# Forming the high and low parts of four experts' weights on GpSimd instead of VectorE in a causal attention and mixture-of-experts kernel

## The chip, the cores and the metric

The kernel runs on the 8 cores of one Trainium2 chip. Every core takes one of the 8 sequences and runs the same program; the cores do not talk to each other. The metric is the device time in microseconds (us) of the slowest core. Engine names are those of the profile: PE is TensorE (PEld its weight loads), DVE is VectorE, ACT is ScalarE, POOL is GpSimd, SP is SyncE, which issues DMAs.

## The reference

For each sequence of 1024 tokens of width 256 a causal attention with 16 heads of 16 is followed by a feed-forward layer of 16 routed experts, 8 of them chosen for each token, and one shared expert:

```python
x = x + layernorm(attention(layernorm(x), W1, b1, W2, b2))
x = x + layernorm(ffn(layernorm(x), ...))

# attention: y = x @ W1 + b1; softmax(mask(q k^T / 4)) v for each head; @ W2 + b2
# ffn:
scores = sigmoid(x @ gate_w.T)
inds = top_k(scores + expert_bias, 8)
combine = one_hot(inds) weighted by scores / their sum * 2.826
h = silu(x @ w_gate[e].T) * (x @ w_up[e].T)          # every expert e
y = sum_e combine[e] * (h @ w_down[e].T) + shared expert
```

All is float32. The kernel multiplies in a faster format (fp32r) that keeps fewer bits, so each operand is split into a high part and a low part (what the high part leaves over), and each product is the sum of three: high by high, high by low, low by high.

## The kernel before

**Stages.** The first 40 us or so project the tokens to queries, keys and values. Then comes the attention, until about 218 us of the profiled execution, and then the experts: 17 of them (the shared one is w = 0) by two tiles of 512 tokens.

**The attention** works through 8 halves n = 0 to 7 (`HALVES`); a half is a group of 4 heads by a tile of 512 queries. For each half, PE first computes all scores once ("first"), from which DVE takes the row maxima (line 883); the maxima are transposed by PE, negated by DVE, and written by 4 small DMAs of POOL's queue into rows of `q_stack` (`place_maxima`, line 510). PE then computes the scores again with the maxima subtracted ("second"), ACT takes their exponentials (line 1015), and PE multiplies these with the values (line 1220). The end of a half is a chain across the engines:

- ACT copies the result out of PSUM (`collect`, line 1031);
- POOL's queue gathers the row sums with a DMA (`gather_sums`, line 655);
- DVE inverts them (`invert`, line 796);
- POOL splits the inverses into three bf16 parts (`split_inverse`, lines 645 and 648; the step is called "parts");
- SP issues three DMAs that lay the parts out by head (`spread_parts`, line 575);
- PE spreads them over the partitions with one small matmul (`spread_inverses`, line 1143; the step is called "norm");
- DVE scales the result (`scale`, line 800), ACT rounds it to the high part (line 1001), and POOL forms the low part (`low`, line 659).

While the second tile of queries is attended to, the first tile goes through the output projection, its layer norms (`root` and "x1norm" on POOL, `residual` on DVE, line 771) and the routing.

**One order for all engines.** `attention_schedule()` writes out one list of steps, `ATTENTION`. Each engine walks through this list and does what it has to do for each step, in that order, waiting on semaphores. Nothing overtakes anything on an engine: if PE stands at a "norm" whose DMAs are not there, all later scores stand behind it. A half's later steps are put into the list at fixed distances after its last "values" step.

**The weights.** An expert's three matrices (a = 0, 1, 2; 128 partitions by 512 each) are loaded into one of two staging buffers (`w_stage`), and split into `wh` and `wl`, which lie over the rows of `k_stack`. Keys are still in `k_stack` during the attention, so the split of an expert waits until the halves that read its part of `k_stack` are through (`s_pv`). The splits of experts 0 to 3 are steps of `ATTENTION`, `("split", w, a)`, and DVE did them (lines 783 to 791: a copy, line 788, and a subtraction, line 790). Those of experts 4 to 16 are done by POOL in the expert stage (lines 662 to 673: a product with one, line 668, and a subtraction, line 672). SP loads the next expert into a staging buffer when the last of three subtractions of its former content is done (`s_el`).

**Where the steps stand.** The plan puts the 12 split steps into three stretches of the list. In the list, among the steps that concern POOL:

- expert 0: maxima of half 4, **split(0,0)**, gather(2), **split(0,1)**, **split(0,2)**, low(1), parts(2); then, further on, norm(2) on PE;
- expert 1: root(0), **split(1,0)**, gather(5), **split(1,1)**, x1norm(0), **split(1,2)**, parts(5), maxima of half 7; then norm(5) on PE;
- experts 2 and 3: low(5), **split(2,0)**, gather(6), **split(2,1)**, **split(2,2)**, **split(3,0)**, parts(6), **split(3,1)**, **split(3,2)**, gather(7), low(6); norm(6) on PE comes last in `ATTENTION`, after all scores and values.

Of the kernel before, what the change touches and what calls it, by code (L numbers as in the profile page):

```python
# [7 lines left out]
ALU = mybir.AluOpType  # L8
ACT = mybir.ActivationFunctionType
AX = mybir.AxisListType  # L10
F32 = mybir.dt.float32
# [6 lines left out]
P = 128  # L18
EPS = 1e-5
S, D, H, DH = 1024, 256, 16, 16  # L20
TILE = 512
NT = S // TILE
SUB = TILE // P
KC = D // P
NBLK = S // P
HG = 4
# [20 lines left out]
WBUF = 4  # L47
STAGES = 2
# [5 lines left out]
HALVES = [(0, 0), (0, 1)] + [(g, qh) for qh in range(NT) for g in range(1, NG)]  # L54
# [5 lines left out]
def keys(qh):  # L60

    return SUB * (qh + 1)


def key_count(n, j=0):

    return sum(keys(qh) for _, qh in HALVES[:n]) + j
# [196 lines left out]
def after(eng, sem, n):  # L264

    if n > 0:
        eng.wait_ge(sem, n)
# [62 lines left out]
def build(nc, x_in, w1_in, b1c_in, b1v_in, w2_in, gate_in, ebias_in, w_in, ident_in, masks_in,  # L330
# [4 lines left out]
    with ExitStack() as es:  # L335
        def sb(name, shape, dt=F32):
            return es.enter_context(nc.sbuf_tensor(name, shape, dt))

        def sem(name):
            return es.enter_context(nc.semaphore(name))  # L340
# [13 lines left out]
        es_ = [stage[:, i].rearrange("p (a c n) -> p a c n", a=3, c=KC) for i in range(STAGES)]  # L354
# [10 lines left out]
        def attn(part, g, t):  # L365

            return qk[part][:, g, t * TILE:(t + 1) * TILE] if g < 2 else (xh, xl)[part][:, t, g - 2]
# [8 lines left out]
        wh, wl = weights[:, :, 0], weights[:, :, 1]  # L376
# [26 lines left out]
        one = sb("one", [P, 1])  # L403
# [51 lines left out]
        s_s, s_exp, s_pv, s_on = sem("second_scores"), sem("exped"), sem("values"), sem("attn_raw_done")  # L455
# [6 lines left out]
        s_es = [sem(f"expert_w_loaded{i}") for i in range(STAGES)]  # L462
        s_eh, s_el = sem("expert_w_hi"), sem("expert_w_lo")
        s_gu, s_th, s_g, s_h, s_hh, s_hl = (sem(n) for n in (
            "hidden_products", "tanh", "gated", "hidden", "hidden_hi", "hidden_lo"))
        s_yp, s_acc, s_ob, s_out = sem("y_products"), sem("accumulated"), sem("out_done"), sem("out_stored")
# [6 lines left out]
        last_use = {w: max(n for n, (w_, _) in enumerate(ORDER) if w_ == w) for w in range(NW)}  # L473
# [12 lines left out]
        def fills(g):  # L486


            for par in range(2):
                own = slice(par * BAND + BAND // 2, (par + 1) * BAND)  # L490
                other = slice((1 - par) * BAND, (2 - par) * BAND)
                of = slice(g * HG + par, (g + 1) * HG, 2)
                yield ks[own, of], 1.0
                yield ks[other, of], 0.0
                yield qs[own, :, g * PAIRS:(g + 1) * PAIRS], 0.0
# [18 lines left out]
        with nc.Block() as block:  # L514
# [93 lines left out]
            @block.gpsimd  # L608
            def _(pool):
                pool.memset(one[:], 1.0).then_inc(s_set, 1)  # L610
                pool.memset(exponent[:], -0.5).then_inc(s_set, 1)
                pool.memset(vs[:], 1.0).then_inc(s_vones, 1)
                pool.wait_ge(s_vones, 1)

                pool.wait_ge(s_set, 2)
                filled = 0

                def fill(count):

                    nonlocal filled  # L620
                    for _ in range(count):
                        g, i = divmod(filled, FILLS)
                        if (g, i) == (NG - 2, 0):
                            pool.wait_ge(s_pl, NT * PLACES)
                        dst, value = list(fills(g + 1))[i]
                        after(pool, s_fill, filled)
                        pool.memset(dst.bitcast(F32), value).then_inc(s_fill, 1)
                        filled += 1
                    pool.wait_ge(s_fill, filled)

                fill(1)
                n_x.root(pool, 0)
                pool.wait_ge(n_x.shift, 1)
                fill(3)
                n_x.root(pool, 1)
                pool.wait_ge(n_x.shift, NT)
                fill(FILLS * (NG - 1) - filled)

                def split_inverse(n):

                    pool.wait_ge(s_inv, n + 1)
                    if n >= 2:
                        pool.wait_ge(s_invh, 16 * PARTS * (n - 1))
                    for part in range(PARTS):
                        pool.tensor_copy(parts[:, n % 2, part], inv[:, part]).then_inc(s_part, 1)
                        if part < PARTS - 1:
                            pool.wait_ge(s_part, PARTS * n + part + 1)
                            pool.tensor_tensor(inv[:, part + 1], inv[:, part], parts[:, n % 2, part], ALU.subtract
                                               ).then_inc(s_rest, 1)
                            pool.wait_ge(s_rest, (PARTS - 1) * n + part + 1)  # L650

                def gather_sums(n):

                    pool.wait_ge(s_on, n + 1)
                    pool.dma_start(sums[:, n % 2], on[DH::SLOT, n % 2]).then_inc(s_sum, 16)

                def low(n):
                    pool.wait_ge(s_ah, n + 1)
                    pool.tensor_tensor(attn(1, *HALVES[n]), on[:, n % 2], attn(0, *HALVES[n]).bitcast(F32),
                                       ALU.subtract).then_inc(s_al, 1)  # L660

                def split(w):

                    r = w % WBUF
                    pool.wait_ge(s_es[w % STAGES], 16 * (w // STAGES + 1))
                    pool.wait_ge(s_yp, SUB * (last_use[w - WBUF] + 1))
                    for a in range(3):
                        pool.tensor_tensor(wh[:, r, a].rearrange("p c n -> p (c n)"),  # L668
                                           es_[w % STAGES][:, a].rearrange("p c n -> p (c n)"),
                                           one[:].broadcast_to((P, KC * D)), ALU.mult).then_inc(s_eh, 1)  # L670
                        pool.wait_ge(s_eh, 3 * w + a + 1)
                        pool.tensor_tensor(wl[:, r, a], es_[w % STAGES][:, a], wh[:, r, a].bitcast(F32), ALU.subtract  # L672
                                           ).then_inc(s_el, 1)

                for step in ATTENTION + EXPERTS:
                    if step.kind == "low":
                        low(step.args[0])
                    if step.kind == "gather":
                        gather_sums(step.args[0])
                    if step.kind == "negate":  # L680
                        place_maxima(pool, step.args[0], (0, 1) if step.args[0] >= ROWS_BY_TWO else (1,), s_row)
                    if step.kind == "parts":
                        split_inverse(step.args[0])
                    if step.kind == "root":
                        n_z.root(pool, step.args[0])
                    if step.kind == "x1norm":
                        t, = step.args
                        n_x1.root(pool, t)
                        n_x1.apply_beside(pool, t, lambda s: x[:, t, s], lambda s: xn[:, s])
                    if step.kind == "down":  # L690
                        n = step.args[0]
                        w, t = ORDER[n]
                        if n == last_use[w] and w + WBUF < NW:
                            split(w + WBUF)
                        if w == NW - 1:
                            n_y.root(pool, t)

            @block.vector
            def _(dve):
# [77 lines left out]
                def split_x1(t, x1T):  # L777
                    for c in range(KC):
                        dve.wait_ge(s_x1h, KC * t + c + 1)
                        dve.tensor_tensor(xl[:, t, c], x1T[:, c], xh[:, t, c].bitcast(F32), ALU.subtract  # L780
                                          ).then_inc(s_x1l, 1)

                def split(w, a):

                    dve.wait_ge(s_es[w % STAGES], 16 * (w // STAGES + 1))
                    freed = max(n for n, (g, _) in enumerate(HALVES) if g * HG <= 3 * w + 2)
                    dve.wait_ge(s_pv, key_count(freed + 1))
                    dve.tensor_copy(wh[:, w, a], es_[w % STAGES][:, a]).then_inc(s_eh, 1)
                    dve.wait_ge(s_eh, 3 * w + a + 1)
                    dve.tensor_tensor(wl[:, w, a], es_[w % STAGES][:, a], wh[:, w, a].bitcast(F32), ALU.subtract  # L790
                                      ).then_inc(s_el, 1)

                def invert(n):
                    dve.wait_ge(s_sum, 16 * (n + 1))
# [3 lines left out]
                def scale(n, inverses):  # L798
                    dve.wait_ge(s_sp, n + 1)
                    dve.tensor_tensor(on[:, n % 2], on[:, n % 2], inverses, ALU.mult).then_inc(s_an, 1)  # L800
# [75 lines left out]
                for step in ATTENTION:  # L876
                    token_step(step)
                    if step.kind == "first":
                        n, pr, i, part, par = step.args
# [14 lines left out]
                    if step.kind == "negate":  # L894
                        n, = step.args
# [14 lines left out]
                        invert(step.args[0])  # L910
                    if step.kind == "scale":
                        scale(step.args[0], ps[:, step.bank])
                    if step.kind == "split":
                        split(*step.args)

                for step in EXPERTS:
                    token_step(step)
# [414 lines left out]
```

## Time and profile before

Three runs took 528.26, 530.31 and 531.17 us; the median is 530.31 us. The execution that was profiled took 531.16 us, of which the span from the first to the last instruction of its slowest core (core 2) is 529.4 us; the eight spans lie between 524.2 and 529.4 us.

| engine | busy us | share of the span |
|---|---|---|
| PE (matmul) | 493.2 | 93% |
| PEld (weight load) | 386.7 | 73% |
| DVE | 354.3 | 67% |
| ACT | 200.9 | 38% |
| POOL | 190.3 | 36% |

How it is read: shares are averages over stages that differ. The ends of matmuls are modelled, so a busy PE is not PE at its peak. "Idle before" in a row is how long the engine stood before that instruction, and the arrow names what released it. PEclk is the clock granted to PE as a share of 2.4 GHz; it has two levels, 1.0 and 0.5 (1.2 GHz).

### The profile page before, as it was taken

Reading aid. Unit: us, or ns where it says so; the run is one execution under the profiler, and the core shown is the slowest. Engines: PE = TensorE matmul, PEld = TensorE weight load, DVE = VectorE, ACT = ScalarE, POOL = GpSimd, SP = SyncE. Lnnn points to the kernel's source line nnn. Section 1 sums busy time; section 2 is a strip of 40 time slices with the busy share of each in tenths; the row PEclk is TensorE's granted clock in tenths of the full one; section 3 lists DMA queues with packets and bytes.
Section 4 is the critical chain, followed back from the end, with each engine's and each line's share of the span. In section 5 each row is a group of like instructions: output and inputs, shape, how many; then the busy total and the mean of one; then the engine's idle time right before and its main releaser. Section 6 shows DMA issues by size and latency. Waiting matters only on the chain.

```text
span 529.4 us, 7718 instructions; the slowest of 8 cores (524.2 to 529.4 us)
## 1 busy us (share of the span) xinstructions
PE 493.2 (93%) x2892; PEld 386.7 (73%) x2892; DVE 354.3 (67%) x715; ACT 200.9 (38%) x366; POOL 190.3 (36%) x227
## 2 busy tenths in 40 slices
PE   6899688998999799999999999999999999999991
PEld 3677565666657454688788888888888888888881
DVE  2569775579974965176768667566666757666666
ACT  4441237655462679433232322322232322323233
POOL 8794002333320442204009845423553245500002
PEclk9999789999999999999999999999999999999996
DMA  7369646002000012200001231011101210000002
GB/s 201 92 138 226 133 95 177 5 5 62 3 2 2 2 62 62 61 1 1 2 1 61 67 113 30 31 61 59 61 8 53 61 59 1 1 1 1 0 1 79
DMA packets 14956, 27.57 MB, mean 52 GB/s; under 512 B 5852, under 2 KB 8552, under 8 KB 14920
## 3 DMA queue, kind: packets, MB, share of 16 engines
q1 hardware_dynamic: 13560, 26.87, 18.7%
q0 software_dynamic: 1152, 0.20, 0.5%
q8 instruction: 23, 0.38, 0.3%
q14 instruction: 13, 0.11, 0.1%
q10 hardware_dynamic: 208, 0.02, 0.0%
HBM read 21.53 MB, written 5.24 MB: 51 GB/s over the span
## 4 chain that ended last, share of the span: by engine, by line
PE 77%; DVE 10%; DMA 4%; ACT 3%; issue 2%; POOL 2%; ACTq 1%; SPq 0%; POOLq 0%
PE banks L276 56%; PE banks L1118 11%; PE banks L1220 6%; DVE max L883 3%; PE banks L1122 2%; DMA w_stage<-in_w 2%; ACT probs L1015 1%; DMA sums<-attn_raw 1%; PE banks L1093 1%; DMA q_stack<-neg_max 1%; ACT normed L319 1%; DVE probs L829 1%; DVE norm_x_stats L774 1%; DVE norm_y_stats L297 0%; ACTq L510 0%
## 5 line engine op out<-in xcount | busy, mean ns | idle before, releaser
L276 PE MATMUL banks<-xT_hi,k_stack 128*128 128x512 f32 x544 | 176.7, 396 | 1.1 <-issue 0.8
L276 PEld LDWEIGHTS banks<-xT_hi,k_stack 128*128 128x128 f32 x544 | 102.3, 188 | 24.9 <-issue 1.7
L883 DVE TENSOR_REDUCE max<-banks 128x1 f32<-128x512 f32 (+3 forms) x160 | 93.7, 627 | 31.3 <-PE banks L1122 20.9
L1015 ACT ACTIVATE probs<-banks 128x512 f32<-128x512 f32 (+2 forms) x160 | 82.0, 559 | 78.1 <-PE banks L1122 62.0
L276 PE MATMUL banks<-xT_lo,k_stack 128*128 128x512 f32 x272 | 107.5, 395 | 0.0
L276 PEld LDWEIGHTS banks<-k_stack 128*128 128x128 f32 x816 | 101.9, 190 | 4.3 <-DVE k_stack L813 0.9
L276 PE MATMUL banks<-k_stack 128*128 128x256 f32 x816 | 103.2, 283 | 0.7 <-DVE k_stack L813 0.7
L1039 ACT ACTIVATE probs<-banks 128x512 f32<-128x512 f32 x68 | 40.5, 598 | 162.4 <-PE banks L276 162.3
L807 DVE SCALAR_TENSOR_TENSOR probs<-probs,banks 128x512 f32<-128x512 f32 x68 | 46.7, 687 | 81.8 <-ACT probs L1039 81.7
L668 POOL TENSOR_TENSOR k_stack<-w_stage,one 128x512 fp32r<-128x512 f32 x39 | 45.0, 1154 | 113.7 <-PE banks L276 113.7
L1118 PE MATMUL banks<-q_stack,k_stack 128*128 128x512 f32 (+2 forms) x192 | 65.1, 393 | 5.6 <-DMA q_stack<-neg_max 4.1
L1118 PE MATMUL banks<-k_stack,q_stack 128*128 128x512 f32 (+2 forms) x192 | 65.1, 390 | 2.7 <-ACT probs L1015 1.0
L276 PEld LDWEIGHTS banks<-xT_lo,k_stack 128*128 128x128 f32 x272 | 51.2, 188 | 10.7
L1118 PEld LDWEIGHTS banks<-q_stack,k_stack 128*128 128x128 f32 x192 | 34.3, 194 | 30.8 <-DVE max L883 13.7
L1043 ACT ACTIVATE k_stack<-probs 128x512 fp32r<-128x512 f32 x68 | 42.7, 628 | 35.7 <-DVE probs L809 35.7
L829 DVE SCALAR_TENSOR_TENSOR probs<-banks,combine,probs 128x256 f32<-128x256 f32 x128 | 53.0, 476 | 2.4 <-PE banks L276 2.4
L672 POOL TENSOR_TENSOR k_stack<-w_stage,k_stack 128x512 fp32r<-128x512 f32 x39 | 50.8, 1302 | 3.1
L813 DVE TENSOR_TENSOR k_stack<-probs,k_stack 128x512 fp32r<-128x512 f32 x68 | 49.0, 723 | 3.0
L809 DVE SCALAR_TENSOR_TENSOR probs<-probs,banks 128x512 f32<-128x512 f32 x68 | 46.7, 687 | 2.3
L1118 PEld LDWEIGHTS banks<-k_stack,q_stack 128*128 128x128 f32 x192 | 34.8, 196 | 17.9 <-DVE max L883 6.2
L1220 PE MATMUL banks<-probs,v 128*32 128x512 f32 (+3 forms) x384 | 41.0, 499 | 5.2 <-ACT probs L1015 4.0
L510 POOL DMA_DIRECT2D q_stack<-neg_max x28 | 14.8, 536 | 60.9 <-DVE neg_max L907 60.9
(120 smaller groups left out, 440.9 us busy)
## 6 DMA issues: line engine op xcount, KB each, us to landing
w_stage<-in_w SPq DMA_DIRECT2D x18, 768.0 KB, 4.6
qk_scratch<-qk_hi SPq DMA_DIRECT2D x8, 256.0 KB, 6.2
qk_scratch<-qk_lo SPq DMA_DIRECT2D x8, 256.0 KB, 6.6
q_stack<-qk_scratch SPq DMA_DIRECT2D x12, 128.0 KB, 3.0
k_stack<-qk_scratch SPq DMA_DIRECT2D x6, 256.0 KB, 5.7
out<-x SPq DMA_DIRECT2D x4, 256.0 KB, 2.2
w_stage<-in_place SPq DMA_DIRECT2D x1, 768.0 KB, 11.9
q_stack<-qk_scratch SPq DMA_DIRECT2D x12, 64.0 KB, 3.1
```

The source lines that it names most:

```text
L276: last = pe.matmul(out, a(c), b(c), start=(c == 0 and n == 0), stop=(c == chunks - 1 and n == 2))
L668: pool.tensor_tensor(wh[:, r, a].rearrange("p c n -> p (c n)"), es_[w % STAGES][:, a].rearrange("p c n -> p (c n)"), one[:].broadcast_to(( ...
L672: pool.tensor_tensor(wl[:, r, a], es_[w % STAGES][:, a], wh[:, r, a].bitcast(F32), ALU.subtract).then_inc(s_el, 1)
L807: dve.scalar_tensor_tensor(v[:, k], th[:, k], 1.0, ps_g[:, k], ALU.add, ALU.mult).then_inc(s_g, 1)
L809: dve.scalar_tensor_tensor(h[:, r, k], v[:, k], 0.5, ps_u[:, k], ALU.mult, ALU.mult).then_inc(s_h, 1)
L813: dve.tensor_tensor(hl[:, r, k], h[:, r, k], hh[:, r, k].bitcast(F32), ALU.subtract).then_inc(s_hl, 1)
L829: dve.scalar_tensor_tensor(y[:, t, s], ps_y(t)[:, s], combine[:, t, s, w - 1:w], y[:, t, s], ALU.mult, ALU.add).then_inc(s_acc, 1)
L883: dve.tensor_reduce(m[:, par[0]:par[-1] + 1, pr, i % SUB], heads(step, par, 0, seen(n, i, part)), AX.X, ALU.max).then_inc(s_mx, 1)
L1015: act.activation(pt[:, key % PROBS, 2 * pr + par[0]:2 * pr + par[-1] + 1, 0:w], heads(step, par, wide - w, wide), ACT.Exp, scale=float(DH) ...
L1043: act.activation(hh[:, n % 2, k], h[:, n % 2, k], ACT.Copy).then_inc(s_hh, 1)
L1118: last = pe.matmul(heads(step, pars, 0, wide)[:, i], lhs(par), rhs(par), start=i == 0, stop=mask_at is None and par == pars[-1])
L1220: last = pe.matmul(po[hd * SLOT:(hd + 1) * SLOT, TILE - w:TILE], vs[:, j, col:col + SLOT], pt[:, key % PROBS, hd, 0:w], start=j == 0, stop ...
```

## The change

The function `split` of DVE goes, and POOL's `split` now does one of the three matrices for each call. During the attention POOL calls it at the "split" steps, where DVE did; in the expert stage it calls it three times in a row, as before. The instructions for one matrix are the two that POOL has used for experts 4 to 16. The list of steps, all semaphores and their counts, and SP's program stay as they are.

```diff
-                def split(w):
+                def split(w, a):
                     r = w % WBUF
                     pool.wait_ge(s_es[w % STAGES], 16 * (w // STAGES + 1))
-                    pool.wait_ge(s_yp, SUB * (last_use[w - WBUF] + 1))
-                    for a in range(3):
-                        pool.tensor_tensor(wh[:, r, a]..., es_[w % STAGES][:, a]..., one..., ALU.mult).then_inc(s_eh, 1)
-                        ...
+                    if w < WBUF:
+                        freed = max(n for n, (g, _) in enumerate(HALVES) if g * HG <= 3 * w + 2)
+                        pool.wait_ge(s_pv, key_count(freed + 1))
+                    else:
+                        pool.wait_ge(s_yp, SUB * (last_use[w - WBUF] + 1))
+                    pool.tensor_tensor(wh[:, r, a]..., es_[w % STAGES][:, a]..., one..., ALU.mult).then_inc(s_eh, 1)
+                    pool.wait_ge(s_eh, 3 * w + a + 1)
+                    pool.tensor_tensor(wl[:, r, a], es_[w % STAGES][:, a], wh[:, r, a].bitcast(F32), ALU.subtract
+                                       ).then_inc(s_el, 1)
...
+                    if step.kind == "split":            # POOL's walk through the steps
+                        split(*step.args)
...
-                def split(w, a):                        # DVE
-                    dve.wait_ge(s_es[w % STAGES], 16 * (w // STAGES + 1))
-                    freed = max(n for n, (g, _) in enumerate(HALVES) if g * HG <= 3 * w + 2)
-                    dve.wait_ge(s_pv, key_count(freed + 1))
-                    dve.tensor_copy(wh[:, w, a], es_[w % STAGES][:, a]).then_inc(s_eh, 1)
-                    dve.wait_ge(s_eh, 3 * w + a + 1)
-                    dve.tensor_tensor(wl[:, w, a], es_[w % STAGES][:, a], wh[:, w, a].bitcast(F32), ALU.subtract
-                                      ).then_inc(s_el, 1)
...
-                    if step.kind == "split":            # DVE's walk through the steps
-                        split(*step.args)
```

## Rows read from the trace of the kernel before

**Rows 1.** The page's chain that ended last, by engine, shares of the span.

```profile
PE 77%; DVE 10%; DMA 4%; ACT 3%; issue 2%; POOL 2%; ACTq 1%; SPq 0%; POOLq 0%
```

**Rows 2.** Windows of core 2: stretch, its length, each engine's busy time, PEclk, DMA.

```profile
112.00:126.00 14.00, 13.34 (x96) 9.07 (x92) 13.23 (x25) 7.26 (x15) 5.30 (x11) 1.00 0.21 57
```

**Rows 3.** Groups of instructions by form, DVE's splits: count | busy us, mean ns.

```profile
L788 DVE CAST k_stack<-w_stage 128x512 fp32r<-128x512 f32 x12 | 5.2, 430 | 5.7 <-PE banks L1220 5.7
L790 DVE TENSOR_TENSOR k_stack<-w_stage,k_stack 128x512 fp32r<-128x512 f32 x12 | 9.3, 772 | 0.4
```

**Rows 4.** Timeline of POOL, expert stage: start us, us, engine, line, operation, count.

```profile
289.42 1.04 POOL L668 TENSOR_TENSOR k_stack<-w_stage,one 128x512 fp32r<-128x512 f32 x1
290.54 1.29 POOL L672 TENSOR_TENSOR k_stack<-w_stage,k_stack 128x512 fp32r<-128x512 f32 x1
```

**Rows 5.** Timeline of POOL where expert 0's splits come to stand.

```profile
114.09 2.27 POOL L510 DMA_DIRECT2D q_stack<-neg_max  x4 [3.66 <-DVE neg_max L907]
116.35 0.73 POOL L655 DMA_DIRECT2D sums<-attn_raw  x1
120.56 1.27 POOL L659 TENSOR_TENSOR qk_lo<-attn_raw,qk_hi 128x512 fp32r<-128x512 f32 x1 [3.48 <-ACT qk_hi L1001]
122.61 0.20 POOL L645 CAST inverse_parts<-inverse 128x16 bf16<-128x16 f32 x1 [0.77 <-DVE inverse L796]
```

**Rows 6.** Timeline of DVE, expert 0's last split.

```profile
120.72 1.66 DVE L790 TENSOR_TENSOR k_stack<-w_stage,k_stack 128x512 fp32r<-128x512 f32 x1
```

**Rows 7.** Timeline of SP: the DMAs of parts(0), parts(2) and parts(5).

```profile
91.68 1.88 SPq L575 DMA_DIRECT2D inverse_by_head<-inverse_parts  x3
...
123.95 1.75 SPq L575 DMA_DIRECT2D inverse_by_head<-inverse_parts  x3
...
188.12 1.72 SPq L575 DMA_DIRECT2D inverse_by_head<-inverse_parts  x3
```

**Rows 8.** Timeline of PE: norm(0), norm(2), norm(5) and norm(6).

```profile
95.28 0.38 PE L1143 MATMUL banks<-inverse_by_head,spread 12*128 12x512 bf16 x1
...
127.81 0.38 PE L1143 MATMUL banks<-inverse_by_head,spread 12*128 12x512 bf16 x1
...
191.96 0.38 PE L1143 MATMUL banks<-inverse_by_head,spread 12*128 12x512 bf16 x1
...
217.60 0.39 PE L1143 MATMUL banks<-inverse_by_head,spread 12*128 12x512 bf16 x1
```

**Rows 9.** What PE waited for longest, 126 to 160 us: us, times, longest.

```profile
PE banks L1220 <- ACT probs L1015: 0.9, 1, 0.9
```

**Rows 10.** Timeline of PE after a long wait, and windows around it, core 2.

```profile
57.54 0.77 PE L1118 MATMUL banks<-q_stack,k_stack 128*128 128x512 f32 x1 [4.05 <-DMA q_stack<-neg_max]
...
57.00:63.50 6.50, 5.96 (x19) 5.31 (x20) 3.40 (x7) 1.79 (x3) 0.00 (x0) 0.50 0.46 114
```

**Rows 11.** Windows of core 0, then of core 1: an idle PE, and the stretch behind.

```profile
21.70:23.70 2.00, 0.00 (x0) 0.00 (x0) 2.00 (x6) 0.18 (x1) 1.94 (x2) 1.00 0.86 320
24.00:28.00 4.00, 4.00 (x12) 3.12 (x12) 1.06 (x2) 0.69 (x1) 3.88 (x3) 0.59 0.30 72
...
22.90:24.90 2.00, 0.03 (x1) 0.03 (x1) 2.00 (x6) 0.15 (x1) 1.94 (x2) 1.00 0.93 267
25.00:29.00 4.00, 4.00 (x18) 3.24 (x19) 1.53 (x4) 1.72 (x3) 3.88 (x3) 1.00 0.48 131
```

**Rows 12.** Timeline of DVE around expert 1's splits, and the end of half 6.

```profile
179.65 0.41 DVE L771 TENSOR_TENSOR x<-x,normed 128x256 f32<-128x256 f32 x1
...
202.14 0.43 DVE L788 CAST k_stack<-w_stage 128x512 fp32r<-128x512 f32 x1 [5.66 <-PE banks L1220]
```

**Rows 13.** What PE waited for, 175 to 190 us: us, times, longest.

```profile
PE banks L1118 <- DVE max L883: 1.3, 2, 0.8
```

**Rows 14.** Timeline of POOL: x1norm(0) begins, parts(5) begins.

```profile
181.24 0.24 POOL L308 TENSOR_SCALAR norm_x_shift<-norm_x_meanvar 128x4 f32<-128x4 f32 x1 [2.22 <-DVE norm_x_meanvar L303]
...
186.77 0.19 POOL L645 CAST inverse_parts<-inverse 128x16 bf16<-128x16 f32 x1
```

## What the change will do to the time

> **What bounds the kernel now.** I read the chain that ended last first: PE holds 77% of it and DVE 10% [rows 1]. So an instruction that leaves DVE shortens the span only where PE stands waiting for DVE. The windows come next. Where expert 0 is split, PE is busy 13.34 of 14.00 us and DVE 13.23 [rows 2]: the two run neck and neck, and PE's 0.66 idle us are all that a faster DVE could take out of this stretch. Then the list of waits: around expert 1's splits PE waited for DVE's maxima for 1.3 us in two pieces, the longer 0.8 [rows 13]. Where experts 2 and 3 are split, DVE had itself stood for 5.66 us before the first split [rows 12], so there DVE is not late at all. The 12 splits cost DVE 5.2 + 9.3 = 14.5 us [rows 3], but the places where that holds PE up add to about 0.66 + 1.3 = 2 us. Last I read POOL's timeline at the three places, since there the change adds work, and all that stands behind it in POOL's order ends in a "norm" step in which PE waits.
>
> **The price of a split on POOL.** From product to subtraction 290.54 - 289.42 = 1.12 us, and the subtraction takes 1.29: 2.41 us for one matrix [rows 4], against 0.43 + 0.77 = 1.20 on DVE [rows 3]. Waits on loads and on `s_pv` cost nothing: expert 0 and 1 lie in their buffers, and half 1 (for expert 0), half 5 and half 6 are the halves that have just ended when their splits come up.
>
> **Expert 0.** POOL's maxima DMAs end at 114.09 + 2.27 = 116.36, and it goes on to gather(2) at once [rows 5]. Now split(0,0) stands between: gather(2) starts at 116.36 + 2.41 = 118.77 and ends 0.73 later, at 119.50. Two more splits end at 124.32. low(1), whose input was there at 120.56, takes 1.27 and ends at 125.59. Only then comes parts(2), which started at 122.61 before [rows 5]; its sums, gathered 2.4 us later than before, are there by then. From parts(2)'s start to SP's first DMA it is 123.95 - 122.61 = 1.34 us [rows 5, 7], so SP issues at 126.93 instead of 123.95. How long from there to norm(2)? No row shows PE waiting for these DMAs, so I bound it: in the tightest case PE ran norm(0) 95.28 - 91.68 = 3.60 us after SP began, and issuing the three alone takes 1.75 [rows 7, 8]. I take 3.4, near the upper end, because the last of the three DMAs is issued over 1.1 us after the first and has still to land. norm(2) then runs at 130.3 instead of 127.81 [rows 8]: **2.5 us late** (0.9 to 2.7), and PE, up to 0.66 sooner there, stands for 2.5 to 3.2 us. Queued behind it on PE are all scores, so DVE and ACT run dry. Some of that comes back: DVE is by then free of three splits (3.6 us) and of the 0.97 us by which its last subtraction was stretched (1.66 [rows 6] against about 0.69). PE's 0.9 us wait for ACT behind norm(2) [rows 9], where ACT stood behind DVE's scaling and that behind a backlog of maxima, should go. Net 2.5 - 0.9 = +1.6 us. What is late next is nothing that PE needs soon: low(1) and expert 2's load move by 2 to 5 us, and their readers come tens of us later.
>
> **The clock.** A PE that stands for 2.5 us or more tends to come back at the lower of its two levels. After 4.05 us idle core 2 ran at 0.50 for 6.5 us [rows 10]. After 2.0 us idle, which all cores have early on, core 0 had 0.59 over the next 4 us and core 1 had 1.00 [rows 11]; four of the eight cores went each way. At 0.59 over 4 us, 4 x 0.41 = 1.6 us of work at full rate are lost; at 0.50 over 6.5 us, 3.2. In this stretch PE has no slack to take that from. I take that the clock falls, because the wait is longer than the early 2.0 us, and **+1.7 us**, near the shorter case. The metric is the slowest of eight cores, so one slow core that falls is enough.
>
> **Expert 1.** split(1,0) finds POOL idle and ends before gather(5) is due. POOL is then free at 181.24 - 2.22 = 179.02 [rows 14]; split(1,1) fills 179.02 to 181.43, where x1norm(0) is due at 181.24. On the same stretch DVE does the residual's additions, the last at 179.65 [rows 12]. Beside a POOL subtraction DVE's own grew by 0.97 us [rows 6], so I let the residual come 0.5 us late (0 to 1.0): x1norm(0) starts at 181.7. It took 186.77 - 181.24 = 5.53 us [rows 14] with two of DVE's splits beside it; these took 2 x 1.20 of DVE's time, which is the most that it can gain, so 3.1 to 5.5; I take 4.5. It ends at 186.2, split(1,2) at 188.6, and parts(5), 188.12 - 186.77 = 1.35 us long [rows 7, 14], at 190.0. With 3.4 us of DMAs norm(5) runs at 193.4 instead of 191.96 [rows 8]: **+1.4 us** (0 to 2.6). The 0.8 us that PE no longer waits for split(1,1) on DVE [rows 13] does not count beside it: PE comes to norm(5) sooner and waits longer.
>
> The Trainium skill, SBUF — State Buffer, section "SBUF: two separate sides", states that VectorE's instructions with two SBUF inputs and GpSimd's share one port pair, which whoever starts first holds for its whole instruction. By that rule the last residual addition stands until POOL's product ends at 180.06, 0.4 us late; without it the 0.5 us would be nothing and the sum 0.5 less. The stretched subtraction in rows 6 agrees.
>
> **Experts 2 and 3.** Half 6 is through at 202.14 [rows 12]. split(2,0) ends at 204.55, gather(6) at 205.3, three more splits at 212.5, parts(6) at 213.9, and with 3.4 us norm(6) could run at 217.3; PE comes to it at 217.60 [rows 8]. So **0** (up to +0.5): its cover is the long run of scores and values of half 7, and it is 0.3 us from its end. The last two splits end at 218.7, about when half 7's sums are due; norm(7) has expert products ahead of it. Loads of experts 4 and 5 start later, long before their use.
>
> **Sum.** 1.6 + 1.7 + 1.4 + 0 = +4.7 us on the profiled execution's 531.16 us (its span 529.4 and 1.8 around it). That execution lies 0.85 above the median; on the median of 530.31 I get **535.0 us**.
>
> **Rivals.**
> - *The clock holds at norm(2).* Core 1 kept it after 2.0 us [rows 11]. Then +3.0: 533.3 us. Against it: the wait is longer here.
> - *The clock falls a second time, or stays down longer.* PE's wait at norm(5) is 1.4 to 2.2 us, which may do. Another 1.7: +6.4, 536.7 us; with the upper ends of the norms, 538.
> - *Not slower: the parts travel faster than I price them.* If SP's three DMAs are in place 1.75 us after their first issue, norm(2) is 0.9 late, which is what comes back behind it, norm(5) is met (190.0 + 1.75 is before 191.96), norm(6) too; PE then stands too short for the clock to fall, and 0.8 us of waits for split(1,1) are gained: 529.5 us. It decides from about 1.9 us of travel downwards. For it: no row shows PE waiting for these DMAs. Against it: the last is issued more than 1.1 us after the first, which leaves it under 0.8 us to land.
> - *The change does not do what it says* can hardly be: the two instructions are those of rows 4, on the same tiles and counts.
>
> **How the numbers follow.** Forecast 0.42, no fall of the clock 0.26, a second fall 0.10, fast travel 0.22. About 0.5% (2.7 us) is what a measurement of this kernel can tell from no change. The forecast and the second fall are slower; no fall (+3.0) straddles the bound and is split in half; fast travel gives 0.13 within and 0.09 faster, the latter if DVE's relief buys more than the idle times show. Slower 0.65, same 0.26, faster 0.09. The range goes from 530.5, inside the fast-travel case, to 538.0.
>
> **What would show it.** PE's rows at norm(2): an idle of 2.5 to 3.2 us before it, released by SP's DMAs; PEclk below 1.0 within the next few us on most cores; norm(2) to norm(5) otherwise as far apart as before. At norm(5) an idle of 1.4 to 2.2 us; at norm(6) none. SP's DMAs of parts(2) 3.0 us, of parts(5) about 1.9 us later relative to PE's work. DVE's busy time 14 to 15 us less, POOL's 28 more. I am wrong if PE does not stand at norm(2), if PE's idle times for DVE turn out to be worth more than 2 us, or if POOL's splits take longer than 2.41 beside DVE, in which case norm(6) stands as well.

## The result, and the profile after

| | before | after |
|---|---|---|
| median of the runs, us | 530.31 | 538.12 (537.18 to 539.09) |
| ratio to the kernel before | 1 | 1.0163 [1.0142, 1.0185] |
| profiled execution, us | 531.16 | 538.53 |
| span of its slowest core, us | 529.4 | 536.7 (core 3) |
| PE busy, us | 493.2 | 498.0 |
| DVE busy, us | 354.3 | 342.5 |
| POOL busy, us | 190.3 | 214.8 |

The change costs 1.6%, where 4.7 us (0.9%) were forecast; 538.12 lies just above the range. DVE gave up 11.8 us of work and POOL took on 24.5 (its lines 671 and 675, the splits, grew by 28.0; its other steps took less). On the page of after, the chain that ended last answers to [rows 1]: POOL's share has grown from 2 to 8%, and its splits are named in it.

```profile
PE 498.0 (93%) x2892; PEld 388.5 (72%) x2892; DVE 342.5 (64%) x691; ACT 200.9 (37%) x366; POOL 214.8 (40%) x251
...
PE 70%; DVE 10%; POOL 8%; DMA 4%; ACT 3%; issue 3%; SPq 1%; ACTq 0%; POOLq 0%
```

Where the time sits is best read from PE's timeline, as the distances between the starts of two norm steps. All cores of before agree in them within 0.3 us, so they serve as a ruler. The table gives core 3 in both kernels; the last column sets against it what the prediction made of the stretch.

| stretch | before, us | after, us | longer by | predicted |
|---|---|---|---|---|
| norm(1) to norm(2) | 11.60 | 13.75 | 2.15 | 2.5 |
| norm(2) to norm(3) | 11.78 | 12.39 | 0.61 | 0.8 (the clock's 1.7 less the 0.9 us wait for ACT) |
| norm(3) to norm(4) | 15.53 | 15.52 | 0 | 0 |
| norm(4) to norm(5) | 36.73 | 39.03 | 2.30 | 1.4 |
| norm(5) to norm(6) | 25.65 | 26.98 | 1.33 | 0 |
| norm(6) to norm(7) | 9.78 | 10.98 | 1.20 | 0 |
| norm(7) to the end | 302.0 | 302.0 | 0 | 0 |

The sum is 7.6 us. The span of core 3 has grown by 536.7 - 528.1 = 8.6; the missing 1.0 lies ahead of norm(1), which comes anywhere between 109 and 116 us on a core, in before as in the kernels below. The expert stage gives nothing back: 302.0 us in both.

PE's timeline of after, core 3 (start, us, engine, line, operation, and in brackets how long PE stood before and what ended it), shows the four places; the norm rows answer to [rows 8], line 1137 being 1143 of before.

```profile
129.81 0.37 PE L1137 MATMUL banks<-inverse_by_head,spread 12*128 12x512 bf16 x1 [2.53 <-DMA inverse_by_head<-inverse_parts]
...
185.93 0.50 PE L1112 MATMUL banks<-q_stack,k_stack 128*128 128x512 f32 x1 [2.27 <-DVE max L879]
...
196.75 0.37 PE L1137 MATMUL banks<-inverse_by_head,spread 12*128 12x512 bf16 x1 [1.68 <-DMA inverse_by_head<-inverse_parts]
...
223.73 0.39 PE L1137 MATMUL banks<-inverse_by_head,spread 12*128 12x512 bf16 x1
...
231.50 0.47 PE L276 MATMUL banks<-xT_hi,k_stack 128*128 128x512 f32 x1 [0.73 <-DVE probs L805]
...
234.71 0.37 PE L1137 MATMUL banks<-inverse_by_head,spread 12*128 12x512 bf16 x1 [0.17 <-DMA inverse_by_head<-inverse_parts]
```

At norm(2) (129.81) PE stands 2.53 us for SP's DMAs; at 185.93 it stands 2.27 us for a maximum of DVE, a wait that the prediction did not have; at norm(5) (196.75) 1.68 us; norm(6) (223.73) is met; on the way to norm(7) two small waits are new.

**Expert 0.** POOL and, at the end, SP in the timeline of core 3; they answer to [rows 5] and [rows 7]. The first SP row holds two steps, parts(2), which begins it, and parts(3).

```profile
113.96 2.01 POOL L510 DMA_DIRECT2D q_stack<-neg_max  x4 [3.66 <-DVE neg_max L903]
115.99 1.05 POOL L671 TENSOR_TENSOR k_stack<-w_stage,one 128x512 fp32r<-128x512 f32 x1
117.12 1.27 POOL L675 TENSOR_TENSOR k_stack<-w_stage,k_stack 128x512 fp32r<-128x512 f32 x1
118.33 0.74 POOL L655 DMA_DIRECT2D sums<-attn_raw  x1
...
123.82 1.30 POOL L659 TENSOR_TENSOR qk_lo<-attn_raw,qk_hi 128x512 fp32r<-128x512 f32 x1
125.06 0.20 POOL L645 CAST inverse_parts<-inverse 128x16 bf16<-128x16 f32 x1
...
126.40 12.07 SPq L575 DMA_DIRECT2D inverse_by_head<-inverse_parts  x6
...
193.43 1.73 SPq L575 DMA_DIRECT2D inverse_by_head<-inverse_parts  x3
```

A split lasts 118.33 - 115.99 = 2.34 us, POOL never rests, and parts(2) begins 125.06 - 113.96 = 11.10 us after the maxima's DMAs, against 122.61 - 114.09 = 8.52 in [rows 5]: 2.6 later. From SP's first DMA to the norm it is 129.81 - 126.40 = 3.41 us at norm(2) and 196.75 - 193.43 = 3.32 at norm(5).

**The clock.** The windows of core 3 (stretch, length, busy time of PE, PEld, DVE, ACT, POOL, granted clock, DMA); the first answers to [rows 2].

```profile
112.00:126.00 14.00, 13.54 (x104) 9.38 (x101) 10.63 (x20) 7.37 (x16) 11.55 (x16) 1.00 0.11 16
...
129.00:134.50 5.50, 4.69 (x19) 3.65 (x23) 3.62 (x7) 1.71 (x3) 0.93 (x1) 0.69 0.01 0
197.00:202.00 5.00, 5.00 (x26) 2.94 (x24) 3.29 (x20) 2.35 (x5) 0.90 (x2) 0.66 0.02 3
```

Behind norm(2) 5.50 x (1 - 0.69) = 1.7 us of full rate are lost, and behind norm(5) again 5.00 x (1 - 0.66) = 1.7. Every fall behind norm(2) and around expert 1, on whatever core, has this size or twice it. The first occurred on 7 of the 8 cores, the second, ahead of norm(5) or behind it, on all 8.

**Expert 1.** DVE and POOL in the timeline of core 3 where x1's residual is added; the additions answer to [rows 12], POOL's steps to [rows 14].

```profile
181.53 1.39 DVE L777 TENSOR_TENSOR x<-x,normed 128x256 f32<-128x256 f32 x1
181.58 1.06 POOL L671 TENSOR_TENSOR k_stack<-w_stage,one 128x512 fp32r<-128x512 f32 x1
182.72 1.36 POOL L675 TENSOR_TENSOR k_stack<-w_stage,k_stack 128x512 fp32r<-128x512 f32 x1
...
183.19 1.17 DVE L777 TENSOR_TENSOR x<-x,normed 128x256 f32<-128x256 f32 x1
...
185.53 0.24 POOL L308 TENSOR_SCALAR norm_x_shift<-norm_x_meanvar 128x4 f32<-128x4 f32 x1 [1.45 <-DVE norm_x_meanvar L303]
...
192.09 0.19 POOL L645 CAST inverse_parts<-inverse 128x16 bf16<-128x16 f32 x1
```

An addition that takes 0.41 us by itself [rows 12] takes 1.39 beside POOL's product and 1.17 beside its subtraction. Each ends 0.28 us after the POOL instruction beside it (182.92 after 182.64, 184.36 after 184.08). They are the last two of four; the first two, which no split stands beside, take 0.42 each. The maxima of the next scores stand behind them on DVE, and PE behind the maxima.

### The profile page after: what moved, and what is told of

The parts are those of the page before. It is cut to its first block, busy times and chain, and to the rows that moved or that the text cites. A ratio compares the mean times of both kernels' runs of the same rounds, so it can differ in the third digit from the quotient of the medians.

```text
span 536.7 us, 7744 instructions; the slowest of 8 cores (529.2 to 536.7 us)
## 1 busy us (share of the span) xinstructions
PE 498.0 (93%) x2892; PEld 388.5 (72%) x2892; DVE 342.5 (64%) x691; ACT 200.9 (37%) x366; POOL 214.8 (40%) x251
## 4 chain that ended last, share of the span: by engine, by line
PE 70%; DVE 10%; POOL 8%; DMA 4%; ACT 3%; issue 3%; SPq 1%; ACTq 0%; POOLq 0%
PE banks L276 53%; PE banks L1112 9%; PE banks L1214 4%; DVE max L879 3%; DMA sums<-attn_raw 2%; POOL k_stack L675 2%; POOL k_stack L671 2%; PE banks L1116 2%; ACT normed L319 1%; DMA inverse_by_head<-inverse_parts 1%; PE banks L1087 1%; DVE x L777 1%; DMA x<-in_x 1%; POOL q_stack L510 1%; SPq L575 1%
## 5 line engine op out<-in xcount | busy, mean ns | idle before, releaser
L671 POOL TENSOR_TENSOR k_stack<-w_stage,one 128x512 fp32r<-128x512 f32 x51 | 57.6, 1129 | 119.2 <-PE banks L276 113.8
L675 POOL TENSOR_TENSOR k_stack<-w_stage,k_stack 128x512 fp32r<-128x512 f32 x51 | 66.2, 1298 | 4.0
L276 PEld LDWEIGHTS banks<-xT_lo,k_stack 128*128 128x128 f32 x272 | 51.2, 188 | 10.8
```

Of the source, the lines that this page charges most:

```text
L276: last = pe.matmul(out, a(c), b(c), start=(c == 0 and n == 0), stop=(c == chunks - 1 and n == 2))
```

## The experiments

Every kernel starts from after and changes what its diff shows. The distances are of PE's norm steps, in us, over the eight cores of the profiled execution; norm(3) to norm(4) is 15.5 to 15.6 everywhere.

| kernel | 1 to 2 | 2 to 3 | 4 to 5 | 5 to 6 | 6 to 7 | ratio to before |
|---|---|---|---|---|---|---|
| before | 11.6-11.9 | 11.8 | 36.7-36.8 | 25.6-25.7 | 9.8 | 1 |
| after | 13.7-13.8 | 11.8-13.6 | 39.0-39.7 | 25.4-27.0 | 10.5-11.6 | 1.0163 [1.0142, 1.0185] |
| only0 | 13.7-13.9 | 12.3-13.8 | 36.7-36.8 | 25.6-25.7 | 9.8 | 1.0048 [1.0029, 1.0068] |
| only1 | 11.6-12.5 | 11.8 | 39.1-40.4 | 25.4-28.4 | 9.8 | 1.0063 [1.0043, 1.0083] |
| only23 | 11.6-11.7 | 11.8 | 36.7-36.8 | 25.6-25.7 | 10.3-12.6 | 1.0033 [1.0015, 1.0051] |
| e0_later | 11.1-11.2 | 11.8 | 39.0-40.2 | 25.4-28.5 | 10.5-12.1 | 1.0079 [1.0059, 1.0098] |
| e1_later | 13.7-13.9 | 12.4-13.4 | 35.5 | 28.0-30.7 | 10.8-13.8 | 1.0116 [1.0101, 1.0131] |
| e12_later | 13.7-14.2 | 12.3-13.5 | 37.2-38.7 | 25.6-25.7 | 11.0-12.6 | 1.0130 [1.0115, 1.0146] |
| late_load | 13.7-13.8 | 11.8-13.6 | 38.9-39.7 | 25.4-27.0 | 9.8 | 1.0103 [1.0088, 1.0118] |
| fill | 13.6-13.7 | 11.8 | 39.0-39.8 | 25.4-26.9 | 10.4-13.4 | 1.0147 [1.0127, 1.0167] |
| quiet_places | 11.1-11.2 | 11.8 | 35.5 | 26.1 | 9.8-11.3 | 0.9980 [0.9963, 0.9997] |

### One expert's part at a time: only0, only1, only23

The named experts' splits stay on POOL; the others go back to DVE, with its instructions of before, and count their own semaphores.

```diff
+BY_DVE = (1, 2, 3)        # only0;  (0, 2, 3) in only1,  (0, 1) in only23
...
+                    if step.kind == "split" and step.args[0] in BY_DVE:       # DVE's walk
+                        split(*step.args)
...
-                    if step.kind == "split":                                  # POOL's walk
+                    if step.kind == "split" and step.args[0] not in BY_DVE:
```

> Only expert 0's three splits on GpSimd, those of experts 1 to 3 on VectorE as before. Theory (three separate places, of which this is the first): TensorE stands about 2.5 us before norm(2), the granted clock falls after it on most cores, norm(1) to norm(2) grows by about 2.1 us and norm(2) to norm(3) by 0 to 1.7, all later distances are those of the kernel before; 533 to 534 us, +3 on the kernel before. Rival (the loss is the port pair that GpSimd and VectorE share, wherever the splits stand): expert 0's splits meet hardly any VectorE instruction with two SBUF inputs, so within 1 us of the kernel before.

> Only expert 1's three splits on GpSimd, the others on VectorE as before. Theory: two of the residual's additions on VectorE take over 1 us instead of 0.41, TensorE stands 2.3 us for a maximum instead of 0.5 + 0.8, then again 0.8 to 1.7 us before norm(5), and the clock falls once between; norm(4) to norm(6) grows by 2.6 to 3.8 us; 533 to 534 us, +3 on the kernel before. Rival (the places depend on each other: it is the state that expert 0's delay leaves behind that makes expert 1's place dear): under +1.

> Only the splits of experts 2 and 3 on GpSimd, the others on VectorE as before. Theory (expert 5's load now starts just ahead of the last gather of row sums, which then lands late): norm(6) is met, norm(6) to norm(7) grows by 0.7 to 1.4 us, nothing else changes; 531 to 532 us, +1 on the kernel before. Rival (the last stretch is free, and what norm(6) to norm(7) shows in the changed kernel comes from the delays before it): within 0.3 us of the kernel before.

The table shows each part in its own stretch and nowhere else. In only0 the distances up to norm(3) grow as in after, by 2.7 us and more, and all behind is as before. In only1 both waits of expert 1 are there, 2.26 us beside the residual and 0.6 to 3.1 at norm(5). In only23 norm(6) is met, and what comes late is norm(7). The three excesses add to 0.48 + 0.63 + 0.33 = 1.44%, within the interval of after's 1.63%: three separate costs, the third of which the prediction held for nothing.

### Expert 0 behind low(4): e0_later

```diff
+move("split", (0, 0), "low", (4,))       # take the step out, put it in behind the named one
+move("split", (0, 1), "split", (0, 0))
+move("split", (0, 2), "split", (0, 1))
```

> The changed kernel with expert 0's three split steps moved in the common list to behind low(4), where GpSimd stood idle for 12 us; all 12 splits stay on GpSimd. Theory (the order on GpSimd's queue, not its speed): no wait at norm(2), no fall of the clock there, norm(1) to norm(3) as in the kernel before or up to 0.5 us less; 535 us, 3 less than the changed kernel. Rival (the splits cost what they cost on GpSimd wherever they stand, by the port pair or by its lower speed): 538 us.

PE's timeline, core 0, norm(2), the values behind it, and norm(3):

```profile
121.46 0.38 PE L1148 MATMUL banks<-inverse_by_head,spread 12*128 12x512 bf16 x1
...
125.45 1.06 PE L1225 MATMUL banks<-probs,v 128*32 128x512 f32 x8 [0.87 <-ACT probs L1020]
...
133.23 0.38 PE L1148 MATMUL banks<-inverse_by_head,spread 12*128 12x512 bf16 x1
```

The same six instructions for expert 0, still on POOL, cost nothing here: no wait at norm(2), no fall of the clock, and 11.14 us from norm(1) to norm(2), 0.47 less than before. So for expert 0 it is the place in POOL's order that costs, not POOL's lower speed, and the relief of DVE is worth about half a microsecond in this stretch. The 0.87 us wait for ACT [rows 9] stays although DVE is three splits ahead.

### Expert 1 elsewhere: e1_later and e12_later

```diff
+move("split", (1, 0), "parts", (5,))     # e1_later
+move("split", (1, 1), "negate", (7,))    # e1_later: behind the maxima of half 7
+move("split", (1, 2), "low", (5,))       # e1_later and e12_later
```

> The changed kernel with expert 1's split steps moved: the first to behind parts(5), the second to behind the maxima of half 7, the third to behind low(5). Experts 0, 2 and 3 stay as in the changed kernel. Theory: the residual's additions take 0.41 us again, TensorE's 2.3 us wait and the wait at norm(5) go, norm(4) to norm(5) is 36.0 to 36.7 us and norm(5) to norm(6) 25.6; 534.5 us, 3.5 less than the changed kernel. Rival (GpSimd's lower speed, wherever the splits stand): 538 us.

> The changed kernel with only the last split of expert 1 moved, to behind low(5); the first two stay, so GpSimd still works beside the residual, but parts(5) no longer has a split just ahead of it. Theory (two causes one after the other in expert 1's place): the 2.27 us wait beside the residual stays and the clock still falls after it; the wait at norm(5) goes; norm(4) to norm(5) 38 us, against 39.0 to 39.7 in the changed kernel and 36.7 before; 537 us. Rival (it is one cause, the parts that come late, and the wait beside the residual costs nothing by itself): norm(4) to norm(5) 36.7 us, 535 us.

In e1_later the first half of the expectation holds: norm(4) to norm(5) is 35.5 us, 1.2 less than before and somewhat better than expected, without either wait. The residual's four additions take 0.41 to 0.42 us again on all eight cores, as in quiet_places; in after, only1 and e12_later, where splits stand beside the last two, these take 1.4 and 1.2 on every core. So it is the splits beside them that hold them. The second half misses, since norm(5) to norm(6) grows by 2.3 us and more. The timeline of core 2 shows why (DVE and POOL) and what comes of it (PE):

```profile
192.59 1.46 DVE L860 TENSOR_TENSOR normed<-normed 128x64 f32<-128x64 f32 x1
192.91 1.05 POOL L682 TENSOR_TENSOR k_stack<-w_stage,one 128x512 fp32r<-128x512 f32 x1
194.04 1.28 POOL L686 TENSOR_TENSOR k_stack<-w_stage,k_stack 128x512 fp32r<-128x512 f32 x1
194.09 1.31 DVE L861 TENSOR_TENSOR normed<-normed 128x64 f32<-128x64 f32 x1
...
196.90 0.51 PE L1123 MATMUL banks<-q_stack,k_stack 128*128 128x256 f32 x2 [1.13 <-DVE attn_raw L807]
```

Split (1,1) had come beside two tiny steps of the routing, a comparison and a product, each with two inputs in SBUF. They take 0.22 us each in before and 1.46 and 1.31 here: what happened to the residual happens again, on operands a quarter as wide.

e12_later moves only the last of the three and so parts the two waits of after. The wait at norm(5) is gone; the 2.26 us beside the residual stay. On core 1, the only one where the clock held, norm(4) to norm(5) is 37.23, 0.5 over before; on the seven cores where it fell it is 38.6 to 38.7, another 1.4 to 1.5. So the wait beside the residual is worth 0.5 us by itself and some 1.9 with the clock, even with norm(5) met.

### Expert 5's load behind the last parts: late_load

The load now comes behind `spread_parts(NH - 1)`, which issues the three DMAs of parts(7).

```diff
-                        sp.wait_ge(s_el, 3 * (w + 1))
-                        load_expert(w + STAGES)
+                        if w + STAGES < WBUF + STAGES - 1:
+                            sp.wait_ge(s_el, 3 * (w + 1))
+                        if w + STAGES < WBUF + STAGES - 1:
+                            load_expert(w + STAGES)
                 spread_parts(NH - 1)
+                sp.wait_ge(s_el, 3 * WBUF)
+                load_expert(WBUF + STAGES - 1)
```

> The changed kernel with one line of SyncE's order moved: expert 5's load is issued behind the last three DMAs of inverses, instead of ahead of the last gather's landing. Theory (the 0.75 MB load and the last gather of row sums share the DMA engines): the gather lands in 2.3 us again, norm(6) to norm(7) is 9.8 us instead of 10.5 to 11.6, the rest stays; 537 us, 1 less than the changed kernel. Rival (the gather is late because GpSimd issues it late, behind the last split): no change, 538 us.

First the timeline of after, core 3: SP's load of expert 5, POOL's gather of half 7's sums, and DVE's reciprocal, which needs them.

```profile
224.56 0.33 SPq L568 DMA_DIRECT2D w_stage<-in_w  x1
224.75 0.71 POOL L655 DMA_DIRECT2D sums<-attn_raw  x1 [0.22 <-issue]
...
229.83 0.25 DVE L792 RECIPROCAL inverse<-sums 128x16 f32<-128x16 f32 x1 [4.99 <-DMA sums<-attn_raw]
```

Then that of late_load, core 5: the gather, the reciprocal, the load.

```profile
223.44 0.71 POOL L659 DMA_DIRECT2D sums<-attn_raw  x1 [0.22 <-issue]
...
226.91 0.25 DVE L796 RECIPROCAL inverse<-sums 128x16 f32<-128x16 f32 x1 [3.39 <-DMA sums<-attn_raw]
...
230.34 0.49 SPq L568 DMA_DIRECT2D w_stage<-in_w  x1
```

In after the 768 KB load is issued 0.19 us ahead of the small gather. From gather to reciprocal it is 5.08 us there (4.6 to 5.7 over the cores), 3.47 in late_load (2.3 to 3.8), and 2.1 to 3.4 in before. Behind the reciprocal stands DVE's share of the expert products, for which PE waits at 231.50. With the load behind, norm(6) to norm(7) is 9.77 to 9.79 on all eight cores, as in before, although half 7's sums are still gathered behind all the splits: the load alone made this cost. The ratio falls from 1.0163 to 1.0103, which is more than the 0.33% that only23 gives to this stretch, but not beyond what the intervals of the three allow.

### The clock kept up: fill

Ten matmuls of 512 columns run ahead of norm(2), into a bank that norm(2) overwrites.

```diff
+                        for _ in range(10 if step.args[0] == 2 else 0):
+                            pe.matmul(ps[:, step.bank], identr[:], ks[:, H - 1, 0:TILE], start=True, stop=True)
```

> The changed kernel with 10 matmuls of 512 columns, whose result is overwritten, put in TensorE's order just ahead of norm(2), so that TensorE works while it waits. Theory (the granted clock falls because TensorE stood): norm(2) comes at the same time or up to 0.2 us later, the clock does not fall behind it, the loss of 1.7 us of clock goes, but the 0.9 us wait for ScalarE comes back, so norm(2) to norm(3) is 11.8 us instead of 12.4 on most cores and 13.5 on two; 537 us. Rival (the clock falls for another reason, as the load of all engines): it falls as before, 538 us.

PE's timeline, core 0:

```profile
125.91 2.55 PE L1226 MATMUL banks<-k_stack,ident_r 128*128 128x512 f32 x10
128.55 0.39 PE L1137 MATMUL banks<-inverse_by_head,spread 12*128 12x512 bf16 x1
...
132.54 1.07 PE L1214 MATMUL banks<-probs,v 128*32 128x512 f32 x8 [0.86 <-ACT probs L1009]
```

The clock now holds behind norm(2) on all eight cores, where it fell on seven. What PE did in the gap is thus what decided over the clock. But norm(2) to norm(3) falls only from 12.4 (on most cores) to 11.8: with the clock up, the wait for ACT is back (0.86 us), and with the clock down it had gone. A fall that loses 1.7 us of full rate costs 0.6 here; on the two cores of after where it was twice as long it cost 1.7 and 1.8. The ratio moves from 1.0163 to 1.0147, within both intervals.

### All twelve splits on POOL, in other places: quiet_places

Expert 0 as in e0_later; (1,0) behind parts(5) and the rest of expert 1 behind low(5); expert 5's load as in late_load.

```diff
+move("split", (1, 0), "parts", (5,))
+move("split", (1, 1), "low", (5,))
+move("split", (1, 2), "split", (1, 1))
```

> All 12 splits on GpSimd, in quiet places: expert 0's behind low(4), expert 1's first behind parts(5) and its other two behind low(5), where VectorE has no instruction with two SBUF inputs, those of experts 2 and 3 as in the changed kernel, and expert 5's load behind the last DMAs of inverses. Theory (order and port pair, not GpSimd's speed): no wait before a norm, no stretched VectorE instruction, the clock at 1.0 from norm(1) on; norm(1) to norm(2) 11.1 us (11.6 before), norm(4) to norm(5) 35.5 (36.7 before), all else as before: 1.7 us less than the kernel before, 528 us, ratio 0.997. Rival (GpSimd's slower splits must cost something wherever they stand): slower than the kernel before.

POOL's timeline, core 1: parts(5) begins right behind x1norm(0), and the split behind both.

```profile
184.71 0.19 POOL L663 CAST inverse_parts<-inverse 128x16 bf16<-128x16 f32 x1
...
185.97 1.04 POOL L689 TENSOR_TENSOR k_stack<-w_stage,one 128x512 fp32r<-128x512 f32 x1
187.09 1.28 POOL L693 TENSOR_TENSOR k_stack<-w_stage,k_stack 128x512 fp32r<-128x512 f32 x1
```

PE's timeline, norm(6):

```profile
216.05 0.37 PE L1155 MATMUL banks<-inverse_by_head,spread 12*128 12x512 bf16 x1 [0.34 <-DMA inverse_by_head<-inverse_parts]
```

The same work on the same engine is now no dearer than on DVE: 0.998, a little faster than before with the interval just below 1. The distances say -0.46 to norm(2), -1.23 to norm(5), +0.44 to norm(6), where PE now waits 0.34 us for SP's DMAs: -1.25 us, 0.24% of the time. After's 1.6% came from where the steps stand: from what waits behind each split and works beside it, and from the load's place. Two parts of the expectation missed, the wait at norm(6), and on one core of eight the clock: on core 7 it fell behind norm(6), and norm(6) to norm(7) is 11.3 us there.

## Why the prediction was wrong, step by step

The direction and the first mechanism, at norm(2), were right; three terms behind it were not. Expert 1's delay was priced too low (1.4 us taken, 2.3 measured), and two costs were put at nothing: the second fall of the clock (1.3 us) and expert 5's load beside the last gather (1.2 us). A fourth, the 0.9 us that was to come back, had a wrong reason.

- **norm(2).** Held: the splits stand ahead of gather(2) and parts(2), the travel that was bounded between 1.75 and 3.6 us and taken at 3.4 is 3.41, PE stands 2.53 us, and norm(2) is 2.15 late (2.5 predicted). The rival of fast travel falls with it.
- **"Some of that comes back: ... PE's 0.9 us wait for ACT ... should go."** It went only where the clock fell. On core 5 of after, and on all of fill, the clock held, the wait stayed (0.87 and 0.86 to 0.89 us) and norm(2) to norm(3) was 11.8 as before. The reason given (DVE freed of three splits) was wrong: in e0_later DVE is as free, and the wait stands. The 0.9 and the clock's 1.7 were not two terms: 0.9 us is slack that a slow PE uses up. Together the two came to 2.15 + 0.61 = 2.8 us, against 3.3, which is near by luck: what took the wait away was the slower clock and not DVE's relief.
- **Expert 1, "I let the residual come 0.5 us late".** This term was mis-sized. Each of two additions was held, one beside the product, one beside the subtraction: (1.39 - 0.41) + (1.17 - 0.41) = 1.7 us. Measured from norm(4) (at 157.72 in after, 155.19 on core 2 of before), x1norm(0) began 27.81 us on against 26.05, 1.8 late. x1norm(0) took 192.09 - 185.53 - 2.4 = 4.2 us (4.5 taken), so norm(5) was 2.3 late, inside the 0 to 2.6 that were given and 0.9 above the 1.4 taken. I priced only the last addition, since the prediction read the residual as the start of x1norm(0) and not as work of DVE ahead of the next maxima. The Trainium skill, SBUF — State Buffer, section "SBUF: two separate sides", states that VectorE's instructions with two SBUF inputs and GpSimd's share one port pair, which whoever starts first holds for its whole instruction; that could have been applied to each addition. The rows agree in that each held addition ended just after the POOL instruction beside it. Who had started first they do not settle, as the addition at 181.53 is recorded 0.05 us ahead of the product.
- **The second fall of the clock**, a rival at 0.10 with 536.7 to 538 us, is what happened, on all eight cores of after. On three, the slowest among them, it came behind norm(5), and norm(5) to norm(6) is 27.0 us there, +1.33 on core 3; on the five where it came ahead, PE reached norm(5) later and its wait there took part of the loss. The prediction tied the fall to the wait at norm(5). In e12_later, where that wait is gone, the clock fell on seven of eight cores all the same: the wait beside the residual is enough, and it was not in the prediction at all.
- **Experts 2 and 3.** "norm(6) ... PE comes to it at 217.60", met with 0.3 us to spare by the forecast: right, it is met on every core of after and of only23. "Loads of experts 4 and 5 start later, long before their use" looked at the loads' readers and not at what travels beside them: expert 5's load, released by the last split, ran into the gather of half 7's sums, +1.2 us. Taken out by late_load.
- **The idle times for DVE** (0.66 and 1.3 us) as the most that its relief can bring: borne out by e0_later (0.47) and e1_later (1.2). DVE's busy time fell by 11.8 us, not 14 to 15; the two held additions alone took 1.7 us back.

Sum on core 3: 2.8 + 2.3 + 1.3 + 1.2 = 7.6 us, against 3.3 + 1.4 + 0 + 0 = 4.7.

What stays open: no run held the clock up around expert 1, so the share of the second fall there rests on comparing cores (the 0.5 us without a fall in e12_later on a single one); by what means the load delays the gather was not tested; and the rows do not settle which of two engines had the residual's operands first.

## What to carry to other kernels

Work that is moved to an idle engine is priced in the order of that engine's queue: look for the step behind it that another engine will wait for, and put the work behind that step; the same twelve splits cost 1.6% in one order and nothing in another. Then go through the other engine's instructions beside each moved one, down to the smallest, and through the transfers that the last of them releases: the two held additions (1.7 us) and the load (1.2 us) came near what the queue cost at norm(2) (2.2 us). Where PE's slack and a slower clock meet, count them together, as slack that was there before pays part of the fall.

## What the hardware showed that was not expected

- A VectorE instruction with two SBUF operands beside POOL's splits was held by about one POOL instruction whatever its own size: 0.41 us became 1.39 and 1.17 (additions, 128x256), 0.22 us became 1.46 and 1.31 (a comparison and a product, 128x64).
- Where PE stood 2.5 to 3.0 us at norm(2) (after, only0, e1_later, e12_later, late_load), the clock fell to the lower level (1.2 GHz) on 38 of 40 cores, on 10 while PE still stood and on 28 within 1.9 us after it had gone on; with ten matmuls in the gap it fell on 0 of 8. The 28 falls lost 1.7 us of full rate each, but cost only 0.6 us, as PE would have waited 0.9 us for ACT; the 10 lasted twice as long and cost 1.6 to 2.0.
- A 768 KB load issued 0.19 us ahead of a small gather took the gather's way to its reader from 2.1 to 3.4 us up to 4.6 to 5.7.
